# Gathering fewer edge tiles on GpSimd and copying more columns on ScalarE and VectorE in a graph layer

### What does this kernel compute?

```python
def reference(x, src, dst, edge_attr_64, ...):          # x [12500, 64], 400,000 edges sorted by dst
    h = jnp.maximum(_layernorm(x, axis=-1), 0.0)
    # the graph layer, on h:
    out = jnp.concatenate([h[src], edge_attr_64], axis=1)
    out = jax.nn.selu(out @ W1a + b1a) @ W1b + b1b
    summed = jax.ops.segment_sum(out, dst, num_segments=12500)
    counts = jax.ops.segment_sum(ones, dst, num_segments=12500)
    mean = summed / jnp.maximum(counts, 1.0)[:, None]
    g = jnp.concatenate([h, mean, u[batch]], axis=1)
    return x + jax.nn.selu(g @ W2a + b2a) @ W2b + b2b
```

### Which lines change?

Even chunks have three tiles without a gather and odd ones four, so GpSimd issues 22 and 21 gathers in a chunk in place of 23. SyncE still fetches 48 rows. The columns that are copied rise from 208 to 336 in the list of an even chunk (152 by VectorE, 184 by ScalarE) and to 464 in that of an odd one (208 and 256). The addresses are held as two-byte integers; all are multiples of 4 from 16512 up. Turns are now multiples of 8 columns and most are longer than the 24 addresses of one run. VectorE has a PSUM area of its own for each parity. ScalarE's waits for the list and for the masked columns (`cols_ok`) move from ahead of its first `E` of a chunk to behind it, into the first turn; VectorE's own wait for `cols_ok` goes.

```diff
-LEFT_TILES = ((2, 4), (4, 4))
-LEFT = len(LEFT_TILES) * TILE
+LEFT_TILES = (((2, 4), (3, 4), (4, 4)), ((1, 4), (2, 4), (3, 4), (4, 4)))
 ROWS = 48
-ROWS_AT = LEFT - ROWS
-DVE_COLS = range(0, 88)
-ACT_COLS = range(88, ROWS_AT)
-DVE_TURNS = (20, 16, 16, 16, 20)
-ACT_TURNS = (24, 24, 24, 24, 24)
-assert sum(DVE_TURNS) == len(DVE_COLS) and sum(ACT_TURNS) == len(ACT_COLS)
+COLS = [len(tiles) * TILE - ROWS for tiles in LEFT_TILES]
+COLS_MAX = max(COLS)
+LEFT = COLS_MAX + ROWS
+DVE_TURNS = ((32, 32, 32, 32, 24), (40, 48, 40, 40, 40))
+ACT_TURNS = ((32, 40, 40, 40, 32), (48, 48, 48, 56, 56))
+DVE_COLS = [range(0, sum(turns)) for turns in DVE_TURNS]
+ACT_COLS = [range(sum(turns), n) for turns, n in zip(DVE_TURNS, COLS)]
+assert all(sum(turns) == len(which) for turns, which in zip(ACT_TURNS, ACT_COLS))
+DVE_MAX = max(map(len, DVE_COLS))
+ACT_MAX = max(map(len, ACT_COLS))
...
-GATHERS = [GT - sum(g == q for g, _ in LEFT_TILES) for q in range(CG)]
-LAST_GATHERS = GATHERS[CG - 1]
+GATHERS = [[GT - sum(g == q for g, _ in tiles) for q in range(CG)] for tiles in LEFT_TILES]
+LAST_GATHERS = [of_group[CG - 1] for of_group in GATHERS]
...
-    pair_dram = nc.dram_tensor("pair_of", (CHUNKS, LEFT), I32, kind="Internal").ap()
-    half_dram = nc.dram_tensor("half_of", (2, CHUNKS, LEFT), F32, kind="Internal").ap()
+    pair_dram = nc.dram_tensor("pair_of", (CHUNKS, COLS_MAX), U16, kind="Internal").ap()
+    half_dram = nc.dram_tensor("half_of", (2, CHUNKS, COLS_MAX), F32, kind="Internal").ap()
...
-        half = x_sb[:, spare:spare + 2 * LEFT].rearrange("p (b e) -> p b e", b=2)
-        pair = [x_sb[0:1, spare + (2 + b) * LEFT:spare + (3 + b) * LEFT].bitcast(I32) for b in range(2)]
+        half = x_sb[:, spare:spare + 2 * COLS_MAX].rearrange("p (b e) -> p b e", b=2)
+        pair_at = spare + 2 * COLS_MAX
+        pair = [x_sb[0:1, pair_at + b * (COLS_MAX // 2):pair_at + (b + 1) * (COLS_MAX // 2)].bitcast(U16) for b in range(2)]
+        assert COLS_MAX % 8 == 0 and pair_at + 2 * (COLS_MAX // 2) <= NT * D - 8 * CHUNKS - 8
...
         out_ps = ps[0:1, 4, NODE_Y:NODE_Y + 1]
         iota_ps = ps[:, 5, 0:WIN]
-        dve_ps = ps[:, 5, BANK - len(DVE_COLS):BANK]
-        act_ps = ps[:, 3, 0:len(ACT_COLS)]
+        dve_ps = [ps[:, 5, BANK - (b + 1) * DVE_MAX:BANK - b * DVE_MAX] for b in range(2)]
...
             def load_lists(c, par):
-                sp.dma_start(pair[par][:, 0:ROWS_AT], pair_dram[bass.ds(c, 1), 0:ROWS_AT]).then_inc(list_in[par], 16)
+                sp.dma_start(pair[par][:, 0:COLS[par]], pair_dram[bass.ds(c, 1), 0:COLS[par]]).then_inc(list_in[par], 16)
                 for j in range(2):
-                    sp.dma_start(half[j * D:(j + 1) * D, par, 0:ROWS_AT],
-                                 half_dram[j, bass.ds(c, 1), 0:ROWS_AT].broadcast_to((D, ROWS_AT))
+                    sp.dma_start(half[j * D:(j + 1) * D, par, 0:COLS[par]],
+                                 half_dram[j, bass.ds(c, 1), 0:COLS[par]].broadcast_to((D, COLS[par]))
...
                     for t in range(GT):
-                        if (q, t) not in LEFT_TILES:
+                        if (q, t) not in LEFT_TILES[par]:
                             gather(G[:, s, t * D:(t + 1) * D], P_dram, par, q * GT + t, g_in[s])
 
             gather_chunk(2, 0, 2, first=True)
...
-                for q, t in LEFT_TILES:
+                for q, t in LEFT_TILES[par]:
                     nc.scalar.copy(G[:, par * CG + q, t * D:(t + 1) * D], zero[:, :].broadcast_to((128, D))).then_inc(blank_ok, 1)
-                nc.scalar.copy(cols[:, par, ROWS_AT:ROWS_AT + ROWS], zero[:, :].broadcast_to((128, ROWS))).then_inc(blank_ok, 1)
+                nc.scalar.copy(cols[:, par, COLS[par]:COLS[par] + ROWS], zero[:, :].broadcast_to((128, ROWS))).then_inc(blank_ok, 1)
 
             turn = [None]
 
-            def fill(par, q):
-                at = sum(ACT_TURNS[:q])
-                for e0, n in runs(ACT_COLS[at:at + ACT_TURNS[q]]):
+            def fill(c, par, q):
+                if q == 0:
+                    act.wait_ge(list_in[par], 48 if isinstance(c, int) else (turn[0] + (2 - par)) * 48)
+                    act.sem_inc(fill_step, 1)
+                    if not (isinstance(c, int) and c < RAW):
+                        act.wait_ge(cols_ok, c - 1)
+                        act.sem_inc(fill_step, 1)
+                at = sum(ACT_TURNS[par][:q])
+                for e0, n in runs(ACT_COLS[par][at:at + ACT_TURNS[par][q]]):
                     _, listed = nc.values_load_multi_w_load_instructions(
                         pair[par][0:1, e0:e0 + n], [mybir.EngineType.Activation], min_val=PAIRS_AT,
                         max_val=PAIRS_AT + 2 * NODES - 4, skip_runtime_bounds_check_because="made from src, which holds rows of x")
                     for e, value in zip(range(e0, e0 + n), listed):
-                        k = e - ACT_COLS[0]
-                        last = nc.scalar.copy(act_ps[:, k:k + 1], pairs[:, held_at(value, PAIRS_AT, NODES // 2)])
+                        k = e - ACT_COLS[par][0]
+                        last = nc.scalar.copy(act_ps[par][:, k:k + 1], pairs[:, held_at(value, PAIRS_AT, NODES // 2)])
                 if q == CG - 1:
                     last.then_inc(act_filled, 1)
 
@@ -637,14 +651,10 @@
                 act.wait_ge(zg_ok, c * CG + (q + 1))
                 if not (first and q < 2):
                     act.wait_ge(s_ok, c * CG + (q - 1))
-                if fills and q == 0:
-                    act.wait_ge(list_in[1 - par], 48 if isinstance(c, int) else (turn[0] + (1 + par)) * 48)
-                    if not (isinstance(c, int) and c < RAW):
-                        act.wait_ge(cols_ok, c - 1)
                 nc.scalar.activation(E[:, slot, :], Z[:, slot, :], ACT.Exp, bias=ln_alpha[:, :])
                 nc.scalar.activation(relu_ps(slot), Z[:, slot, :], ACT.Relu).then_inc(er_ok, 1)
                 if fills and not later:
-                    fill(1 - par, q)
+                    fill(c, 1 - par, q)
 
             def node_hT(m, w):
                 act.wait_ge(w.hT_ps, m + 1)
@@ -668,20 +678,20 @@
                 exp_relu(c, par, 0, fills=fills, later=True)
                 node_hT(m, nd)
                 if fills:
-                    fill(1 - par, 0)
+                    fill(c, 1 - par, 0)
                 exp_relu(c, par, 1, fills=fills)
                 exp_relu(c, par, 2, fills=fills, later=True)
                 node_exp(m, nd)
                 if fills:
-                    fill(1 - par, 2)
+                    fill(c, 1 - par, 2)
                 exp_relu(c, par, 3, fills=fills, later=True)
                 node_vT(m, nd)
                 if fills:
-                    fill(1 - par, 3)
+                    fill(c, 1 - par, 3)
                 exp_relu(c, par, 4, fills=fills, later=True)
                 node_store(m, par, nd, o_out[par])
                 if fills:
-                    fill(1 - par, 4)
+                    fill(c, 1 - par, 4)
 
             for c in range(RAW):
...
 
             def fill(par, q):
-                at = sum(DVE_TURNS[:q])
-                for e0, n in runs(DVE_COLS[at:at + DVE_TURNS[q]]):
+                at = sum(DVE_TURNS[par][:q])
+                for e0, n in runs(DVE_COLS[par][at:at + DVE_TURNS[par][q]]):
                     _, listed = nc.values_load_multi_w_load_instructions(
                         pair[par][0:1, e0:e0 + n], [mybir.EngineType.DVE], min_val=PAIRS_AT,
                         max_val=PAIRS_AT + 2 * NODES - 4, skip_runtime_bounds_check_because="made from src, which holds rows of x")
                     for e, value in zip(range(e0, e0 + n), listed):
-                        k = e - DVE_COLS[0]
-                        last = nc.vector.tensor_reduce(out=dve_ps[:, k:k + 1], in_=pairs[:, held_at(value, PAIRS_AT, NODES // 2)],
+                        k = e - DVE_COLS[par][0]
+                        last = nc.vector.tensor_reduce(out=dve_ps[par][:, k:k + 1], in_=pairs[:, held_at(value, PAIRS_AT, NODES // 2)],
                                                        op=ALU.add, axis=AX.X)
                 if q == CG - 1:
                     last.then_inc(dve_filled, 1)
@@ -878,11 +888,11 @@
             def choose_halves(c, par):
 
                 dve.wait_ge(dve_filled, c - 1)
-                at = slice(DVE_COLS[0], DVE_COLS[-1] + 1)
-                nc.vector.tensor_tensor(cols[:, par, at], dve_ps, half[:, par, at], ALU.mult)
+                at = slice(DVE_COLS[par].start, DVE_COLS[par].stop)
+                nc.vector.tensor_tensor(cols[:, par, at], dve_ps[par][:, 0:len(DVE_COLS[par])], half[:, par, at], ALU.mult)
                 dve.wait_ge(act_filled, c - 1)
-                at = slice(ACT_COLS[0], ACT_COLS[-1] + 1)
-                nc.vector.tensor_tensor(cols[:, par, at], act_ps, half[:, par, at], ALU.mult).then_inc(cols_ok, 1)
+                at = slice(ACT_COLS[par].start, ACT_COLS[par].stop)
```

(69 more changed lines are left out.)

### Where does the old version spend its time?

How to read it: one execution, slowest core, us unless ns; L and a number is a source line. 1 busy time by engine, 2 the same in 40 slices (tenths; PEclk the granted TensorE clock), 3 DMA queues, 4 the chain that set the end, 5 groups by cost and what they waited for, 6 DMA issues and landing times.

```text
span 3645.1 us, 89270 instructions
## 1 busy us (share of the span) xinstructions
PE 2414.8 (66%) x14225; PEld 2337.7 (64%) x14225; DVE 1766.9 (48%) x14540; ACT 2107.7 (58%) x16618; POOL 2717.4 (75%) x2887
## 2 busy tenths in 40 slices
PE   5876666666666666666666766666666666766666
PEld 4876666666666666666666666666666666666665
DVE  6554544444544444444444544445444444444443
ACT  5665655555655555555555655555555555655554
POOL 6577777777777777777777777777777777777775
PEclk9555555555555555555555555555555555555555
DMA  7333323233323333322333323333333332333331
GB/s 177 65 63 70 61 60 60 60 70 61 61 60 60 61 70 61 60 60 60 66 63 64 61 61 61 61 70 62 61 61 61 71 62 61 61 61 64 66 64 34
DMA packets 197752, 236.65 MB, mean 65 GB/s; under 512 B 125011, under 2 KB 141378, under 8 KB 189445
## 3 DMA queue, kind: packets, MB, share of 16 engines
q1 hardware_dynamic: 91386, 136.38, 17.2%
q0 software_dynamic: 92128, 94.52, 14.0%
q10 hardware_dynamic: 14058, 4.23, 0.6%
HBM read 224.89 MB, written 9.98 MB: 64 GB/s over the span
## 4 chain that ended last, share of the span: by engine, by line
POOL 68%; issue 23%; DMA 2%; SPq 2%; DVE 1%; PE 1%; POOLq 1%; ACT 0%; DVEq 0%; ACTq 0%
POOL G L484 68%; DMA G<-message_table,idx 1%; SPq L375 1%; POOLq L506 1%; PE ps L1071 1%; DMA W_pair<-W1a 0%; DVEq L868 0%; SPq L370 0%; DMA message_table<-G 0%; POOLq L507 0%; DVE ps L873 0%; PE ps L1117 0%; DVE Z L912 0%; POOLq L515 0%; ACT sq L545 0%
## 5 line engine op out<-in xcount | busy, mean ns | idle before, releaser
L484 POOL DMA_INDIRECT G<-message_table,idx x2829 | 2669.1, 943 | 889.6 <-issue 856.9
L631 ACT COPY ps<-pairs 128x1 f32 x14760 | 1406.2, 152 | 783.1 <-issue 782.7
L1103 PE MATMUL ps<-hot,S 128*65 128x32 f32 x6250 | 794.7, 294 | 1165.4 <-DVE acc L891 1157.0
L1103 PEld LDWEIGHTS ps<-hot,S 128*65 128x65 f32 x6250 | 741.5, 228 | 1235.1 <-DVE S L921 1234.8
L1117 PE MATMUL ps<-W_edge,ea 65*128 65x64 f32 x6250 | 1450.2, 419 | 0.9 <-DVE flag L994 0.5
L1117 PEld LDWEIGHTS ps<-W_edge,ea 65*128 65x128 f32 x6250 | 1402.1, 332 | 1.2 <-DVE flag L994 0.6
L873 DVE TENSOR_REDUCE ps<-pairs 128x1 f32 x10824 | 720.7, 152 | 548.1 <-issue 545.3
L912 DVE TENSOR_TENSOR Z<-G,ps 128x320 f32<-128x320 f32 x615 | 298.8, 486 | 964.3 <-DMA G<-message_table,idx 933.4
L644 ACT ACTIVATE E<-Z,ln_alpha 128x320 f32<-128x320 f32 x625 | 350.8, 561 | 700.0 <-DVE Z L912 504.5
L921 DVE SCALAR_TENSOR_TENSOR S<-E,ps 128x320 f32<-128x320 f32 x625 | 298.5, 478 | 9.6 <-ACT ps L645 9.6
L901 DVE TENSOR_TENSOR hot<-ps,dstl 128x160 f32<-128x160 f32 x625 | 200.0, 320 | 193.3 <-issue 190.0
(11 more groups left out here) (109 smaller groups left out, 784.6 us busy)
## 6 DMA issues: line engine op xcount, KB each, us to landing
ea<-edge_t SPq DMA_DIRECT2D x125, 800.0 KB
G<-message_table SPq DMA_DIRECT2D x5904, 0.2 KB
G<-message_table,idx POOLq DMA_INDIRECT x2829
x_sb<-half_of SPq DMA_DIRECT2D x246, 52.0 KB
hx<-normed SPq DMA_DIRECT2D x125, 25.0 KB
hx<-x SPq DMA_DIRECT2D x125, 25.0 KB
out<-o_st ACTq DMA_DIRECT2D x125, 25.0 KB
idx<-src_t SPq DMA_DIRECT2D x125, 12.5 KB
```

The source lines that it names most:

```text
L484: pool.indirect_dma_start(dst_rows, None, table, bass.IndirectOffsetOnAxis(idx[par][:, tile:tile + 1], 0)).then_inc(signal, 16)
L631: last = nc.scalar.copy(act_ps[:, k:k + 1], pairs[:, held_at(value, PAIRS_AT, NODES // 2)])
L1103: last = mm(agg_ps, S[:, pq, t, :], hot[:, pq, t, :], start=(t == 0), stop=(t == GT - 1))
```

### What were the times without the change?

| | before |
|---|---|
| median of 3 runs | 3644.88 us (3643.95 to 3651.49) |
| profiled execution: its own time, its span | 3646.92 us, 3645.1 us |
| granted TensorE clock, mean | 0.511 |
| GpSimd (POOL) busy | 2717.4 us, 75% |
| TensorE (PE) busy | 2414.8 us, 66% |
| ScalarE (ACT) busy | 2107.7 us, 58% |
| VectorE (DVE) busy | 1766.9 us, 48% |
| chain that ended last | POOL 68%, issue 23%, DMA 2%, SPq 2% |

### What happened to the run time?

Change in run time: +126.0%.

| | before | after |
|---|---|---|
| median | 3644.61 us (3643.95 to 3651.49, 4 runs) | 8239.69 us (8237.6 to 8240.63, 4 runs) |
| ratio | | 2.260, 95% interval 2.256 to 2.264 |
| span of the profiled execution | 3645.1 us | 8238.8 us |
| busy: POOL, PE, ACT, DVE | 75%, 66%, 58%, 48% | 31%, 31%, 40%, 30% |

A forecast was written before the change was run, and what follows sets the result against it. GpSimd was taken to bound the kernel at 28.9 us a chunk; ScalarE's 23.0 + 9.3 - 3.1 - 1.2 made 28.0, plus 0.5 about 28.5 us, gaining some 45 us over 123 chunks: 3600 us, between 3490 and 3790.

The forecast's parts named there:

- What bounds the kernel before, and what the gathers are worth: GpSimd's gathers bound a chunk at 28.9 us; 21.5 instead of 23 need 27.0 us, saving about 230 us over 123 chunks.
- That ScalarE takes the gain back: ScalarE's work per chunk rises from about 23.0 to 28.0 us, taking most of the 230 us; some 45 us remain gained.
- I assume that one read brings twice as many two-byte addresses: ScalarE's address reads: two-byte lists hide the first run of each turn, saving about 3.1 us a chunk.
- the rest of the sum for ScalarE: Per chunk, besides the two-byte saving: 23.0 us occupied, 9.3 more for copies, 1.2 less waiting, 0.5 for reads and waits.
- the saving of 3.1 us: Time per chunk that ScalarE was to save because two-byte addresses hide the first run of each turn.
- the additional copies: ScalarE makes 100 more copies a chunk at 0.093 us each, adding 9.3 us.
- a shorter wait ahead of the output store: ScalarE's wait for VectorE there, part of a 4.43 us gap, shrinks by about 1.2 us when ScalarE is late.
- later reads and the moved wait: Second and third runs of a turn, about 12 reads of 0.25 us, partly hidden; with the moved wait 0.5 us.
- My strongest case to the other side: ScalarE's later reads not hidden at all: 31 us a chunk, about 3900 us; any slower outcome had chance 0.4.
- both cases that I had worked out: Later reads partly hidden, 28.5 us a chunk and 3600 us; or not hidden, 31 us and about 3900 us.

### Why was the prediction wrong?

The main cause of the 8239.69 us is the way the addresses lie in memory. An engine needs each address in a register. One instruction that loads 24 of them took 1.50 us when they were adjacent four-byte integers (median of 615 in the kernel before) and 5.04 us when they were two-byte ones (the same kernel, with only the lists in two bytes). With the changed kernel's lists back in adjacent four-byte integers, and nothing else of the change undone, it took 4281.72 us; with two-byte lists put alone into the kernel before, that one went from 3651.6 to 4870.53 us.

**What bounds the kernel before, and what the gathers are worth: right.** I took GpSimd for the bound, at 1.26 us a gather, and the 1.5 gathers a chunk that go for about 230 us. With fewer gathers and no additional copies the kernel took 3433.9 us, 218 us less.

**That ScalarE takes the gain back: right in its sign, far too small.** I put the sum for ScalarE at 28.0 us a chunk, 28.5 with what is not hidden, against 28.9 before, and forecast 3600 us. Two steps of it failed.

**The step that failed, first of all: "I assume that one read brings twice as many two-byte addresses".** Nothing in the profile said so; I booked 3.1 us a chunk as saved. In truth the two-byte load is 5.04 / 1.50 = 3.4 times as long. In the changed kernel ScalarE idles 4718.2 us ahead of its copies, 38.4 us for each of 123 chunks, and with four-byte lists 788.7 us, 6.4 us a chunk. The difference of 32.0 us a chunk, or 3930 us, is nearly all of the 3958 us between the two kernels. For each of the 220 addresses of a chunk it is 0.15 us more.

**The second step: the rest of the sum for ScalarE.** With four-byte lists the assumption is out of the way, and the kernel is still 1.172 times slower than before, at 34.1 us a chunk (4281.72 less the 3644.61 - 123 x 28.9 = 90 us outside the chunks, over 123). My sum without the saving of 3.1 us is 28.5 + 3.1 = 31.6 us. One term was right: I put the additional copies at 9.3 us a chunk, and ScalarE's busy time rose by (3237.2 - 2107.7) / 123 = 9.2 us. Two terms failed:

- The idle time ahead of the copies did not shrink. I had 1.2 us off for a shorter wait ahead of the output store and 0.5 us on for later reads and the moved wait, so 0.7 us less. Measured are 783.1 and 788.7 us, 6.4 us a chunk in both kernels. The gap ahead of the output store did fall, from 4.4 to 3.4 us, but the second run of 24 in a turn leaves a gap of 0.45 us each time, and in the first turn of a chunk the gap went from 0.5 to 1.1 us; ahead of some other turns it vanished.
- The loop body stood at nothing. Once per loop ScalarE now idles 2.7 us ahead of its first activation, 159.3 us in all, 1.3 us a chunk.

With 0.3 us of waiting for VectorE's `Z` the terms make 23.0 + 9.2 + 1.3 + 0.3 = 33.8 us, where 34.1 were measured; 23.0 us is what ScalarE was occupied for before, with its 6.4 us ahead of copies. My strongest case to the other side was that the later reads are not hidden at all, 31 us a chunk and 3900 us. Without the saving it would stand at 34 us, next to the measured time, but by luck: the later reads are mostly hidden, since a second run of 8 or 16 addresses leaves no gap. They are also six in a chunk (1352 loads over 123 chunks are eleven, five of them the first of a turn), not twelve, and take 0.5 to 1.5 us each, not 0.25.

With VectorE's additional columns left out 4210.39 us remained, so about nine tenths of the excess is ScalarE's, its loop body included; the last 70 us go with VectorE's columns.

**On the loop body.** From one branch of the loop to the next ScalarE's trace has 310 records in the kernel before and 525 in the changed one, and the instruction traffic rose from 1.41 to 6.08 MB. As the cause of the factor of 2.26 this is refuted, since the kernel with four-byte lists has the same traffic. That the 159.3 us are instruction fetch is read from the place and the traffic; no run isolated it. The Trainium skill, page "Runtime: NRT & Kernel Launch", section "Instruction fetch mechanics", says that an engine other than TensorE holds 512 instructions in two blocks, and that a taken branch to outside of them has to wait for a fetch. ScalarE's trace agrees in kind: behind the branch of the loop its next instruction that is not a queued copy came after 0.2 us in the kernel before and after 3.4 us in the changed one with four-byte lists (medians of 61). The length of the body alone does not settle it, though: VectorE has about 2.8 us there already in the kernel before, with 310 records.

**The range.** It ended at 3790 us, below the 3900 us that I had named as the strongest case to the other side, and both cases that I had worked out booked the saving from the two-byte lists as certain. A changed type on an instruction whose duration I had not looked up was an unknown of its own and should have widened it.

### What carries over to other kernels?

Idle time that is "issue", right ahead of instructions with addresses in registers, is mostly the loading of those registers. The profile's view of the source line that reads them gives the duration of each load; divide it by the number of registers before adding more of them. Keep lists that are read into registers as adjacent four-byte integers, even where two bytes would hold the value: two-byte integers, packed or spread, and four-byte ones with gaps cost 3.4 times as much here. And a saving on the engine that bounds (218 us here) is to be weighed against the whole price of the work on the engine that takes it over: copy, reading, and loop body.

### What did the hardware show that I had not expected?

- The price of an address goes by its layout. Two-byte packed, two-byte in four-byte slots, and four-byte in eight-byte slots took 4870.53, 4867.91 and 4877.31 us in an otherwise unchanged kernel; four-byte adjacent took 3649.93 to 3651.6 us. ScalarE's load of 24 addresses took 5044, 5063 and 5055 ns against 1496 ns. The Trainium skill, in the same section "Instruction fetch mechanics" of "Runtime: NRT & Kernel Launch", gives about 200 ns for each register loaded, even in bulk, and speaks of loads from HBM. The dear forms, which load from SBUF, agree with it (5044 / 24 = 210 ns); the cheap form does not (1496 / 24 = 62 ns).
- Reads of the two engines do not slow each other. ScalarE's median load of adjacent four-byte addresses, each time one of 24, took 1496 ns in the kernel before, 1492 ns with both engines' additional columns and 1493 ns with ScalarE's alone. Among the loads of 24 in the kernel with both, the 509 that VectorE's loads overlap for over half of their time took 1495 ns in the median, and the 218 that none overlaps took 1687 ns, so they were no shorter.
- A load runs beside the copies queued before it, and so is partly hidden. With additional columns on ScalarE alone, copies followed 2030.76 - 2029.93 = 0.83 us after an activation, less than the 1.50 us of their load, because the load had begun 0.8 us ahead of that activation. Where `E` had to wait for `Z`, as in the kernel before, load and activation began together and the copies came 1.55 us later. In the same way a second run of 24 shows a gap of 0.45 us, and one of 16 or 8 none.
